# A twelve-block decoder on one core: 16-head attentions with paired 32-row scores, values as the stationary operand and one projection per batch

## The diff under test

Scores: the spread copies shrink from 16 to 4 masks, and each unit of four heads uses a 32-row slice of queries and keys (c is the slice), two units being issued as a pair into two banks; there are now four score banks. The mask is no longer added on TensorE: queries are scaled by a negative factor, and for each head a VectorE operation adds the positive mask to the negated score, writes it and keeps the row minimum; ScalarE's exponential, also one per head, uses scale -1 and that minimum as its bias. VectorE, not ScalarE, copies the turned weights. The value read has values and ones, padded to 32 columns, as the stationary operand and the 128 columns of turned weights moving, so that its result is transposed; ScalarE copies it out (read_keep), TensorE turns it back (read_turn) into bank 7, which also serves o's transposition and all projections. One projection is made per batch. The value bias, times the output weights, plus the output bias is added once to the target at the start of the stage.

```diff
@@ -1146,34 +1146,36 @@
...
-        prob = [st.sb(f"prob{i}", [128, Q, T]) for i in range(4)]
-        turned = [st.sb(f"turned{i}", [128, Q, T]) for i in range(3)] if softmax else prob
-        top = st.sb("top", [128, 2, Q])
-        rec, o, ot = st.sb("rec", [128, 2, H]), st.sb("o", [128, 2, D]), [st.sb(f"ot{i}", [128, GT]) for i in range(2)]
+        spread = [st.sb(f"spread{i}", [128, Q, T]) for i in range(2)]
+        v1 = [st.sb(f"v1{i}", [128, GB, H, 32]) for i in range(2)]
+        prob = [st.sb(f"prob{i}", [128, Q, T]) for i in range(2 * Q)]
+        turned = [st.sb(f"turned{i}", [128, Q, T]) for i in range(4)] if softmax else prob
+        top = st.sb("top", [128, 2 * Q, Q])
...
-        score = lambda k: ps[:, k % 3, :].rearrange("p (h t) -> p h t", t=T)
-        tp = lambda k: ps[:, 3 + k % 2, :].rearrange("p (h t) -> p h t", t=T)
-        read = lambda n: ps[:, 5 + n % 2, 0:H * (HD + 1)].rearrange("p (h d) -> p h d", d=HD + 1)
-        otp = lambda n: ps[:, 5 + n % 2, 256:256 + T]
+        score = lambda k: ps[:, k % Q, :].rearrange("p (h t) -> p h t", t=T)
+        tp = lambda k: ps[:, 4 + k % 2, :].rearrange("p (h t) -> p h t", t=T)
+        read_t = ps[:, 6, :]
+        read = ps[:, 7, :].rearrange("p (h d) -> p h d", d=32)
+        otp = ps[:, 7, 0:T]
         big = ps[:, 7, :]
...
-                    P_.tensor_tensor(spread[n % 2][:], over(side[:, j * T:(j + 1) * T].unsqueeze(1), 128, H, T),
-                                     over(hmask[:].unsqueeze(2), 128, H, T), ALU.mult).then_inc(S["spread"], 1)
+                    P_.tensor_tensor(spread[n % 2][:], over(side[:, j * T:(j + 1) * T].unsqueeze(1), 128, Q, T),
+                                     over(hmask[:].unsqueeze(2), 128, Q, T), ALU.mult).then_inc(S["spread"], 1)
...
+                def free(g, j):
+                    n = GB * g + j
+                    if n >= 2:
+                        pe.wait_ge(S["o_kept"], min(n - 1, NB))
+
...
-                        ins = E_.matmul(big[:, c], keys[:, t], w["v"][:], start=True, stop="v" not in rows)
-                        if "v" in rows:
-                            ins = E_.matmul(big[:, c], m.ones[:, 0:T], brow["v"][:], start=False, stop=True)
+                        ins = E_.matmul(big[:, c], keys[:, t], w["v"][:], start=True, stop=True)
...
-                        ins = E_.matmul(big[:, c], ot[g % 2][:, c], w["o"][:], start=True, stop="o" not in rows)
-                        if "o" in rows:
-                            ins = E_.matmul(big[:, c], m.ones[:, 0:T], brow["o"][:], start=False, stop=True)
+                        ins = E_.matmul(big[:, c], ot[g % 2][:, c], w["o"][:], start=True, stop=True)
...
+                def consumed(n):
                     g, j = n // GB, n % GB
-                    if c == 0:
-                        pe.wait_ge(S["spread"], n + 1)
-                        pe.wait_ge(S["q_kept"], g + 1)
-                        pe.wait_ge(S["k_kept"], g + 1)
-                    if k >= 3:
-                        pe.wait_ge(S["shifted"], k - 2)
+                    if j == 0 and g + 1 < NG:
+                        pe.wait_ge(S["q_kept"], g + 2)
+                    if j == 1 and g + 1 < NG:
+                        pe.wait_ge(S["k_kept"], g + 2)
+                    if j == 2 and g >= 1:
+                        pe.wait_ge(S["added"], g)
+                    if j == 3 and g + 1 < NG:
+                        pe.wait_ge(S["v_kept"], g + 2)
+
...
+                def scores(n, half):
+                    g, j = n // GB, n % GB
+                    pe.wait_ge(S["spread"], n + 1)
+                    pe.wait_ge(S["q_kept"], g + 1)
+                    pe.wait_ge(S["k_kept"], g + 1)
+                    if n >= 1:
+                        pe.wait_ge(S["max_taken"] if softmax else S["shifted"], Q * (n - 1) + 2 * half + 2)
                     side = qt[g % 2] if softmax else kt[g % 2]
-                    ins = E_.matmul(ps[:, k % 3, :], side[:, j * T:(j + 1) * T], spread[n % 2][:, Q * c:Q * (c + 1), :],
-                                    start=True, stop=not softmax)
-                    if softmax:
-                        mask = neg[:, n:n + 1, :] if mode == "masked" else neg[:]
-                        ins = E_.matmul(ps[:, k % 3, :], m.ident[:], over(mask, 128, Q, T), start=False, stop=True)
+                    for c in (2 * half, 2 * half + 1):
+                        rows_ = slice(32 * c, 32 * (c + 1))
+                        ins = E_.matmul(ps[:, c, :], side[rows_, j * T:(j + 1) * T], spread[n % 2][rows_], start=True, stop=True)
                     ins.then_inc(S["scores"], 1)
...
-                    weights = turned[k % 3] if softmax else prob[k % 4]
+                        if n >= 1:
+                            pe.wait_ge(S["read_kept"], n)
+                    weights = turned[k % 4] if softmax else prob[k % (2 * Q)]
                     for h in range(Q):
-                        ins = E_.matmul(read(n)[:, Q * c + h, :], weights[:, h, :], v1[n // GB % 2][:, n % GB, Q * c + h, :],
-                                        start=True, stop=True)
+                        ins = E_.matmul(read_t[32 * h:32 * (h + 1), c * T:(c + 1) * T], v1[n // GB % 2][:, n % GB, Q * c + h, :],
+                                        weights[:, h, :], start=True, stop=True)
                     ins.then_inc(S["read"], 1)
+
+                def read_turn(n):
+                    pe.wait_ge(S["read_kept"], n + 1)
+                    if n >= 1:
+                        pe.wait_ge(S["o_kept"], n)
+                    for c in range(Q):
+                        ins = E_.transpose(ps[:, 7, c * T:(c + 1) * T], low_o[:, c * T:(c + 1) * T], m.ident[:])
+                    ins.then_inc(S["read_turned"], 1)
 
                 def o_turn(n):
                     pe.wait_ge(S["normed"], n + 1)
-                    E_.transpose(otp(n), o[:, n % 2, :], m.ident[:]).then_inc(S["o_turned"], 1)
+                    E_.transpose(otp, o[:, n % 2, :], m.ident[:]).then_inc(S["o_turned"], 1)
...
+                if rows:
+                    pe.wait_ge(S["row_loaded"], n_rows)
+                    pe.wait_ge(S["v_spread"], 1)
+                    E_.matmul(ps[:, 6, 0:D], bv_wide[:], w["o"][:], start=True, stop=False)
+                    E_.matmul(ps[:, 6, 0:D], m.ones[:, 0:T], brow["o"][:], start=False, stop=True).then_inc(S["bias_made"], 1)
...
+                for half in range(4):
+                    scores(half // 2, half % 2)
                 if softmax:
...
+                    turn(0)
+                for n in range(NB + 4):
+                    g, j = n // GB, n % GB
+                    for c in range(Q):
+                        k = Q * n + c
+                        if softmax and k + 1 < UNITS:
+                            turn(k + 1)
+                        if k == 2 and rows:
+                            pe.wait_ge(S["biased"], 1)
+                        if 2 <= k <= UNITS + 1:
+                            read_out(k - 2)
+                        if c == 0 and 2 <= n <= NB + 1:
+                            o_turn(n - 2)
+                        if c == 2 and 1 <= n <= NB:
+                            consumed(n)
+                            read_turn(n - 1)
+                        if c == 3 and n + 2 < NB:
+                            scores(n + 2, 0)
+                        if c == 0 and 2 <= n + 1 < NB:
+                            scores(n + 1, 1)
+                        if c == 1:
+                            if g + 1 < NG and j != 2 or j == 2 and g >= 1:
+                                free(g, j)
+                            if j == 0 and g + 1 < NG:
+                                q_project(g + 1)
+                            if j == 1 and g + 1 < NG:
+                                k_project(g + 1)
+                            if j == 2 and g >= 1:
+                                out_project(g - 1)
+                            if j == 3 and g + 1 < NG:
+                                v_project(g + 1)
...
-                    A_.activation(prob[k % 4][:], prob[k % 4][:], ACT.Exp).then_inc(S["weights"], 1)
-
-                def keep_turned(k):
-                    act.wait_ge(S["turned"], k + 1)
-                    if k >= 3:
-                        act.wait_ge(S["read"], k - 2)
-                    A_.copy(turned[k % 3][:], tp(k)).then_inc(S["turned_kept"], 1)
+                    act.wait_ge(S["max_taken"], k + 1)
+                    i = k % (2 * Q)
+                    for h in range(Q):
+                        ins = A_.activation(prob[i][:, h, :], prob[i][:, h, :], ACT.Exp, bias=top[:, i, h:h + 1], scale=-1.0)
+                    ins.then_inc(S["weights"], 1)
+
+                def read_keep(n):
+                    act.wait_ge(S["read"], Q * (n + 1))
+                    if n >= 1:
+                        act.wait_ge(S["read_turned"], n)
+                    A_.copy(low_o[:], read_t).then_inc(S["read_kept"], 1)
...
```

(132 more changed lines are left out.)

25 lines of the change are left out of this document (8 added, 17 removed).

## The computation

```python
# x: (32, 128, 128), ctx: (32, 128, 128), mask: (32, 1, 128, 128); H = 16 heads of 8
def _L1_xattn_ref(query, key, value, mask, Wq, bq, Wk, bk, Wv, bv, Wo, bo):
    q, k, v = heads(query @ Wq + bq), heads(key @ Wk + bk), heads(value @ Wv + bv)
    attn = jnp.einsum('bhqd,bhkd->bhqk', q, k) * 8 ** -0.5
    attn = jax.nn.softmax(jnp.where(mask == 0, -jnp.inf, attn), axis=-1)
    return merge(jnp.einsum('bhqk,bhkd->bhqd', attn, v)) @ Wo + bo

# linear attention, q and k after elu + 1, causal, no biases:
#   y_t = sum_(s<=t) (q_t . k_s) v_s / (sum_(s<=t) q_t . k_s + 1e-6)
x = x + _L1_xattn_ref(_layernorm(x), ctx_1024, ctx_1024, mask, ...)
...
x = x + _L3_attn_ref(_layernorm(x), L3_attn_w_attn, L3_attn_w_proj)
...
# the third: causal softmax attention with biases, in the last block
```

## Where the time went without the edit

| what | us |
|---|---|
| median of 3 runs (6459.07 to 6464.8) | 6462.08 |
| time of the profiled execution | 6466.82 |
| span of the profiled execution | 6464.9 |
| PE busy, share of the span | 4719.2, 73% |
| DVE busy, share of the span | 3564.7, 55% |
| ACT busy, share of the span | 1978.5, 31% |
| masked stage (l1x), its weight tiles in work | 2921.9 to 3346.5 |
| linear stage (l3a), its weight tiles in work | 4980.6 to 5230.5 |
| causal stage (l3h), its weight tiles in work | 5694.0 to 6118.7 |
| DVE subtraction of the maximum, 128x512, one | 0.69 |
| ACT copy of turned weights, 128x512, one | 0.59 |
| POOL spread of the keys, 128x2048, one | 3.67 |

### One profiled run, no edit

The page is one execution under the profiler, slowest core; times in us unless marked ns, Lnnn a source line. Parts: engine busy times, 40 slices in busy tenths (PEclk is TensorE's granted clock), DMA queues, the critical chain, the costliest instruction groups (busy, mean ns, idle before and its releaser), DMA issues. The chain is left out here.

```text
span 6464.9 us, 81822 instructions
## 1 busy us (share of the span) xinstructions
PE 4719.2 (73%) x31704; PEld 3688.6 (57%) x31704; DVE 3564.7 (55%) x5763; ACT 1978.5 (31%) x4096; POOL 878.3 (14%) x493
## 2 busy tenths in 40 slices
PE   4612239999999999969977487785475945489858
PEld 2301237877788877856656355554364734356648
DVE  3386635565555655544443588886623563444454
ACT  1010113333333333323432455562032021233304
POOL 0000010000000000003213111110074410022203
PEclk6556669999999999969987798996597975799969
DMA  1000022111111111110001111110121000000011
GB/s 31 0 4 0 0 78 51 35 45 45 40 37 44 45 41 43 36 44 10 1 8 59 43 46 40 46 52 8 53 37 32 1 1 2 5 3 1 2 47 37
DMA packets 276132, 186.22 MB, mean 29 GB/s; under 512 B 213459, under 2 KB 245984, under 8 KB 266419
## 3 DMA queue, kind: packets, MB, share of 16 engines
q1 hardware_dynamic: 259730, 162.96, 8.8%
q0 software_dynamic: 16032, 18.17, 1.5%
HBM read 144.45 MB, written 36.63 MB: 28 GB/s over the span
## 5 line engine op out<-in xcount | busy, mean ns | idle before, releaser
L765 PE MATMUL banks<-x_norm_t,l1a_taps 128*128 128x128 f32 (+3 forms) x4096 | 544.3, 289 | 50.6 <-POOL l1a_taps L733 50.6
L765 PEld LDWEIGHTS banks<-x_norm_t,l1a_taps 128*128 128x128 f32 x4096 | 497.6, 199 | 105.2 <-POOL l1a_taps L733 51.0
L2380 PEld LDWEIGHTS banks<-l2a_state,ident 128*128 128x128 f32 x2048 | 274.8, 214 | 224.7 <-DVE l2a_state L2543 206.0
L2380 PE MATMUL banks<-l2a_state,ident 128*128 128x128 f32 x2048 | 291.0, 302 | 153.5 <-DVE l2a_state L2543 153.5
L190 PE MATMUL banks<-ident,x_norm 128*128 128x128 f32 x352 | 62.7, 361 | 425.7 <-DVE x_norm L155 249.4
L2534 DVE TENSOR_TENSOR_SCAN l2a_state<-l2a_decay,banks 128x1024 f32<-128x1024 f32 x128 | 292.2, 2283 | 71.1 <-PE banks L2369 69.2
L2464 ACT ACTIVATE l2a_decay<-l2a_dt,l2a_rate 128x127 f32<-128x127 f32 x1024 | 304.9, 388 | 21.5 <-DVE l2a_state L2534 21.2
L190 PEld LDWEIGHTS banks<-ident,x_norm 128*128 128x128 f32 x352 | 60.1, 195 | 428.3 <-DVE x_norm L155 251.3
L743 POOL TENSOR_TENSOR l1a_v<-l1a_v,l1a_k_root 128x1024 f32<-128x1024 f32 x32 | 60.8, 1900 | 1764.7 <-ACT l1a_k_root L978 1764.7
L926 ACT ACTIVATE x_norm<-banks 128x512 f32<-128x512 f32 x128 | 76.4, 597 | 676.8 <-PE banks L765 676.8
L1080 DVE TENSOR_TENSOR l1a_ctmp<-l1a_cy,l1a_ca 128x126 f32<-128x126 f32 (+22 forms) x992 | 253.4, 255 | 54.1 <-DMA l1a_ca<-l1a_blocks 21.6
(11 more groups left out here) (747 smaller groups left out, 11064.1 us busy)
## 6 DMA issues: line engine op xcount, KB each, us to landing
l1a_decay<-l1a_decay_rows SPq DMA_DIRECT2D x32, 1024.0 KB, 4.6
x_norm<-l2a_c_rows SPq DMA_DIRECT2D x32, 1024.0 KB, 4.6
l1a_ca<-l1a_blocks SPq DMA_DIRECT2D x64, 256.0 KB, 3.9
l1a_solved<-l1a_cy SPq DMA_DIRECT2D x64, 128.0 KB, 2.6
l1a_yb<-l1a_solved SPq DMA_DIRECT2D x32, 256.0 KB, 3.3
l1a_taps<-L_attn_conv_rows SPq DMA_DIRECT2D x4, 1536.0 KB
l1a_blocks<-ctx_tok SPq DMA_DIRECT2D x64, 64.0 KB, 1.9
l1a_blocks<-ctx_feat SPq DMA_DIRECT2D x64, 64.0 KB, 1.9
```

Of the source, the lines that this page charges most:

```text
L765: ins = E_.matmul(out[:, c * T + late:(c + 1) * T], taps[:, 3 - late, w], m.xt[:, b * T:(b + 1) * T - late], start=(late == 0), stop=(late ...
L2380: ins = E_.matmul(ps[:, 4 + c, j * T:(j + 1) * T], m.ident[:], state[h % RING][:, k * T:(k + 1) * T], start=(half == 0 and k == 0), stop=( ...
```

## Measured

The kernel now needs 2.6% less time.

The changed kernel takes 6287.93 us (median of 4 runs, 6274.46 to 6304.94) against 6460.57 us: a ratio of 0.9736, 95% interval 0.9708 to 0.9765, 173 us less. The forecast of 6240 us had the direction right and was 48 us too low. Both softmax stages became much shorter and the linear stage, of which no change was forecast, became longer.

A forecast was written before the change was run, and what follows sets the result against it. TensorE was taken to bound the two softmax stages, VectorE close behind; each falls to 320 us, 110 saved, twice, the linear stage unchanged: 6462 - 220 = 6242 us. Forecast 6240 us, range 6090 to 6380.

The forecast's parts named there:

- no change was forecast: Linear stage, no mask to lose: scores give back 0.26 us a unit, the turned read and bank 7 take as much.
- the scores of a unit: TensorE, four heads: paired scores in different row groups taken at 0.60 us instead of 0.86.
- its value read: TensorE, per unit: eight passes streaming 128 columns, 0.86 us serially, taken at 0.65 with column-group overlap half expected.
- a batch 9.6 us: Softmax stage: 6.8 TensorE units, 0.44 turning back, 0.2 o's transposition, 0.9 projection, about 1.3 waiting on bank 7.
- waits on bank 7: Softmax stages: about 1.3 us a batch of waiting on the bank that read-turning, o's transposition and projection now share.
- the start about 13 us: Start of a softmax stage: about 13 us for the wider memset and the bias added to the residual.
- a forecast length of 320: Each softmax stage: 9.6 x 32 = 307 us plus about 13 of start, 320 in all, 110 saved.
- Four shift-and-minimum operations: VectorE, per unit: four fused operations near 0.29 us each and the 0.69 copy make 1.85 us.
- 8.0 x 32 = 256: VectorE in a softmax stage: 8.0 us a batch with normalising, close to TensorE's bound.
- its own way to slower: Bank-7 chain runs end to end: 14.5 us a batch, 9 in the linear stage, about 6570 us; slower 0.04.
- -220 us: Whole kernel: 110 us saved in each of two softmax stages, linear stage unchanged, 6462 - 220 = 6242 us.

## Looking back

### Why the forecast was right in direction and too low

**The main cause of the gain is that the mask left TensorE.** Before, TensorE was the limit of the softmax stages: its records cover 441.5 of 453.7 us of the masked one. Adding the mask through the identity took 0.86 of 2.97 us of a unit of four heads. With that matmul put back beside the new VectorE operation, the changed kernel took 6449.48 us instead of 6287.93: each softmax stage rose by 77 to 78 us of the 117 and 125 that it had gained. That is less than the 110 us of the removed passes. In the masked stage TensorE's records covered 93.5 us more, while its clock rose from 0.87 to 0.96, and its idle time fell by 16.8. This prices the passes inside the changed kernel; the mask moved alone in the kernel before was not tried.

**TensorE's work was priced on the right mechanism, and it overlaps more than was taken.** The forecast took 0.60 us for the scores of a unit and 0.65 for its value read. Two units' scores, 32 rows each in different row groups, cover 1.13 us against 1.88 for 128-row scores in the same code, and the value read covers 0.43 us with four heads in four groups of 32 output partitions. The Trainium skill, TensorE: Matmul & The Clock Gate, section "Why this matters for your kernels", says that slices of operands or outputs at different 32-partition offsets run concurrently; the trace agrees, with these 1.13 and 0.43 us. But the pairing paid little: with 128-row scores the softmax stages took only 7 us more. Their granted clock was 0.95 and 0.97 then, and 0.87 and 0.89 with the pairs, and TensorE was no longer alone in setting the pace. Take from the 117 and 125 us the 77 to 78 of the mask and these 7, and 33 and 40 are left; how they divide between the value read, the projections and the biases was not isolated.

**A softmax stage came out near its forecast, in part by luck.** The forecast gave a batch 9.6 us, of which 8.3 were TensorE's work at the full clock and 1.3 waits on bank 7. The middle of the masked stage, first in the changed kernel, then with ScalarE's copy of the turned output moved forward in its queue:

```profile
2941.00:3201.00 260.00, 223.40 (x1751) 125.07 (x1752) 176.74 (x1028) 164.96 (x505) 28.07 (x27) 0.90 0.01 1
```

```profile
2951.00:3151.00 200.00, 195.66 (x1697) 105.87 (x1696) 168.85 (x982) 156.13 (x481) 27.18 (x27) 1.00 0.01 2
```

A batch has 2116 / 32 = 66 of TensorE's records, so the first line holds 26.5 batches of 9.8 us, 8.4 of them covered and 1.4 idle. In the second line, at the full clock, the records cover 7.6 us a batch. So TensorE's work was priced 0.7 us a batch too high, and the clock, taken as full and in fact 0.90, put about as much back: two errors that cancel. In the whole masked stage TensorE idles for 63.5 us, but 16.9 of them are one wait at the start, for the value bias that VectorE prepares behind its wider memsets and the mask; the forecast gave the start about 13 us:

```profile
PE banks L1301 <- DVE l1x_bv_wide L1493: 16.9, 1, 16.9
```

The other 46.6 us are 1.5 a batch. The stages of 336.9 and 326.0 us are not to be held against a forecast length of 320: that was counted down from 430 us, these from 453.7 and 450.7.

**The waits on bank 7 had about the size forecast, and most of them were a matter of order.** TensorE issues a projection only when ScalarE has copied the turned output out of bank 7, and in ScalarE's queue that copy stands behind four exponentials and a 128x512 copy. In the masked stage the records that wait for it, changed kernel:

```profile
  DVE x_res L1473: 26.8, 8
...
  PE banks L1230: 13.5, 7
...
  PE banks L1237: 9.0, 8
...
  PE banks L1219: 7.3, 6
  PE banks L1223: 7.3, 6
```

TensorE's four lines add up to 37.1 us. With the copy moved to the front of the queue, no work added or removed, two of these lines are left, 2.1 and 0.4 us, the kernel took 6124.8 us and the softmax stages 279.0 and 273.7. So 58 and 52 us of each stage were a matter of order. In the masked stage TensorE's idle time fell by 33.5 us, and the same 2116 records covered 24.4 us less, as the clock rose from 0.87 to 0.96. VectorE's waits for the turned weights fell from 111.9 to 34.2 us over both stages.

**VectorE was over-estimated, yet it is on the loop.** Four shift-and-minimum operations were taken at 0.29 us each. Their records last 0.285, but they overlap: 117.0 us for 512, 0.23 each. VectorE's work is 222.6 of 336.9 us, not 8.0 x 32 = 256. A second copy of each turned tile, 84 us more of VectorE, lengthened each softmax stage by 81 us, though VectorE had stood idle for a third of it. In the masked stage TensorE's waits for ScalarE's copy rose from 37.1 to 70.0 us with it and the clock fell from 0.87 to 0.78, so a part of the 81 us came by way of the clock.

**The step that failed is the linear stage: no change was forecast, and it grew from 273.2 to 356.9 us.** It had no mask to lose. The forecast set the gain on the scores against the new turning and the waits, at the full clock. Even its own way to slower, 9 us a batch there, was short: the stage's weight tiles are in work for 332 us, 10.4 a batch. Of the 83.7 us, 52.8 are more idle time of TensorE and 30.9 more time covered by its records. Most of the stage ran at 1.2 GHz, as its timeline shows (changed kernel, TensorE and the VectorE operation that waits for it):

```profile
5081.57 2.07 PE L1219 MATMUL banks<-x_norm_t,l3a_wq 128*128 128x512 f32 x2 [0.87 <-ACT l3a_ot L1395]
...
5087.44 2.08 PE L1261 MATMUL banks<-l3a_spread,l3a_kt 32*128 32x512 f32 x4
...
5089.45 0.66 PE L1281 MATMUL banks<-l3a_prob,l3a_v 128*32 128x128 f32 x8
5089.57 1.29 DVE L1448 TENSOR_TENSOR l3a_prob<-banks,causal 128x512 f32<-128x512 f32 x2 [1.82 <-PE banks L1261]
```

The paired scores cover 2.08 us here and 1.13 in the masked stage: at the lower clock the pair costs more than four full passes at the higher one, 1.88, and VectorE waits 1.82 us for them. The scores decided the clock. With 128-row scores, one after the other, the granted clock was 0.89 and the stage took 323.5 us, though TensorE idled for 70 of them. With paired 32-row scores and the old value read its records covered 310 of 320 us, and the clock was 0.50 throughout, the stage 439.9 us. Whether the clock answers to the 32 rows or to two matmuls side by side was not separated. The Trainium skill, same page, section "What's actually happening", says that the throttled clock is the default and activity releases it. In the stage with the old read, records over 97% of the time went with half the clock, so a high busy share in the profile is no sign that the throttle is off.

The clock is not the whole loss: with 128-row scores the stage stayed 50 us above the one before, with TensorE's records covering less than before, 254 against 261 us, and 70 us of idle time against 12. What is left is the loop through bank 7. In 260 us of that stage TensorE waited 21.8 us for q and k, which pass VectorE, ScalarE and VectorE again before the bank is free, and 21.7 us, 0.87 at a time, for ScalarE's copy of the turned output, which stands behind its 0.59 us copy of the read. With the copy of the output first the linear stage fell from 356.9 to 284.7 us: TensorE's idle time by 19.4 us, and the time that the same 1600 records cover by 52.8, as the clock rose from 0.57 to 0.71. So the order of one queue moved the clock as well. The copy first together with 128-row scores or with the linear stage of the kernel before was not tried.

Of the sum: -220 us were forecast, two softmax stages at -110. They gave -117 and -125, 22 us more than forecast; the linear stage took back 84 in the profiled execution and 73 in two other kernels that share its code. Written as before, with the rest of the change kept, it gave a kernel of 6221.83 us.

### What to carry to other kernels

When work leaves the engine that sets the pace, look next at what stands in front of each hand-over in the other engines' in-order queues: moving one 0.26 us copy ahead of the exponentials and a longer copy gave another 163 us here, nearly as much as the whole change. Here paired 32-row matmuls saved time only while the clock stayed up, 1.13 us against 1.88, and lost it at the lower level, 2.08, so price them at both levels, stage by stage; a variant that pays in one stage can lose in another that shares its code. And judge an engine as harmless not by its idle share but by whether its waits are on the same loop.

### What was not expected of the hardware

- The clock stayed at 0.50 over 320 us in which TensorE's records cover 97% of the time (paired 32-row scores, 128x9 reads), and was 0.89 in a stage where they cover 79% (128-row scores).
- Eight float32 passes of 128 columns into four groups of 32 partitions cover 0.43 us at the full clock, where eight passes of nine columns with 128x128 weights cover 0.96.
- The fused shift-and-minimum shows as two records, the operation of 0.28 us and a read of the accumulator of 0.08, and the next one starts 0.21 us after it.
